# The stage between two layers: earlier exponential, group masks, one matching for all tiles, values inside the projections

**Profile.** The page is one execution under the profiler, slowest core; times in us unless marked ns, Lnnn a source line. Parts: engine busy times, 40 slices in busy tenths (PEclk is TensorE's granted clock), DMA queues, the critical chain, the costliest instruction groups (busy, mean ns, idle before and its releaser), DMA issues. The chain is left out here.

```text
span 2300.1 us, 43203 instructions
## 1 busy us (share of the span) xinstructions
PE 1939.4 (84%) x17023; PEld 1252.2 (54%) x17023; DVE 1805.8 (79%) x2804; ACT 1202.0 (52%) x1546; POOL 1015.8 (44%) x883
## 2 busy tenths in 40 slices
PE   3499999998999999899689997757989999886777
PEld 3267777776677777777455554432235555432323
DVE  6489999999999999999387776677865655567882
ACT  4577666666666666666234342501445555453345
POOL 2456666666666667664210001617750000036650
PEclk9799999999999999999899998956999999999898
DMA  4399998999999999999830000217126545523230
GB/s 131 99 169 173 175 171 159 172 162 169 166 166 164 172 159 173 168 169 168 201 149 0 0 0 19 83 54 188 43 56 140 144 121 129 146 59 93 85 90 31
DMA packets 750407, 282.68 MB, mean 123 GB/s; under 512 B 683234, under 2 KB 738582, under 8 KB 748554
## 3 DMA queue, kind: packets, MB, share of 16 engines
q1 hardware_dynamic: 737930, 254.89, 56.3%
q0 software_dynamic: 12288, 25.21, 3.8%
HBM read 82.64 MB, written 46.33 MB: 56 GB/s over the span
## 5 line engine op out<-in xcount | busy, mean ns | idle before, releaser
L708 DVE TENSOR_TENSOR a_rows<-a_probs,a_rows 128x1024 f16<-128x1024 f32 x272 | 526.9, 1975 | 5.5 <-ACT a_rows L755 4.9
L1605 DVE TENSOR_REDUCE s_pmax<-s_MX 128x1 f32<-128x512 f32 (+3 forms) x640 | 365.4, 606 | 179.6 <-PE s_MX L1389 85.8
L747 ACT ACTIVATE a_probs<-a_S,a_negmax 128x1024 f32<-128x1024 f32 (+7 forms) x384 | 316.6, 862 | 323.8 <-DVE a_negmax L693 168.6
L1535 ACT ACTIVATE s_PT<-s_ST 128x1024 f32<-128x1024 f32 (+3 forms) x320 | 278.7, 895 | 363.0 <-PE s_ST L1408 202.1
L625 PE MATMUL a_S<-k_part,acc 128*128 128x512 f16 (+3 forms) x1920 | 386.9, 350 | 11.5 <-ACT a_probs L747 6.0
L644 PE MATMUL a_O<-v_part,x 128*128 128x129 f16 x4368 | 280.3, 226 | 44.4 <-DVE a_out L702 33.0
L1386 PE MATMUL s_MX<-s_ks,s_qs 102*128 102x512 bf16 (+3 forms) x640 | 227.3, 375 | 98.9 <-DVE s_pmax L1605 77.9
L1282 POOL DMA_INDIRECT xT<-ye,take x128 | 131.0, 1023 | 405.6 <-DMA ye<-s_res 322.5
L644 PEld LDWEIGHTS a_O<-v_part,x 128*128 128x128 f16 x4368 | 268.9, 101 | 54.3 <-DVE a_out L702 40.3
L691 DVE TENSOR_REDUCE a_piecemax<-a_S 128x1 f32<-128x1024 f32 (+7 forms) x256 | 252.4, 986 | 42.8 <-PE a_S L625 31.1
L755 ACT CAST a_rows<-a_probs 128x1024 f16<-128x1024 f32 x272 | 271.8, 1048 | 18.1 <-DMA x<-a_rows 11.1
(11 more groups left out here) (205 smaller groups left out, 3195.2 us busy)
## 6 DMA issues: line engine op xcount, KB each, us to landing
xe<-zeros SPq DMA_DIRECT2D x8, 1024.0 KB, 16.8
s_rows<-xe SPq DMA_DIRECT2D x32, 256.0 KB, 3.1
ye<-s_res SPq DMA_DIRECT2D x32, 256.0 KB, 2.2
s_qs<-qd SPq DMA_DIRECT2D x96, 64.0 KB
s_wg<-in_gate SPq DMA_DIRECT2D x32, 192.0 KB, 3.3
s_wu<-in_up SPq DMA_DIRECT2D x32, 192.0 KB, 3.8
s_wd<-in_down SPq DMA_DIRECT2D x32, 192.0 KB, 4.2
s_ks<-kd SPq DMA_DIRECT2D x18, 256.0 KB, 9.2
```

The source lines that it names most:

```text
L708: v.tensor_tensor(rows[:, n % NR, HALF:], probs[:, n % NP, :], rows[:, n % NR, 0:HALF], ALU.subtract).then_inc(s["rows_low"], 1)
L747: ins = act.activation(probs[:, n % NP, here], S[USE["piece", n] % NS][:, here], ACT.Exp, bias=negmax[:, u % 4, e:e + 1])
L1535: act.activation(PT[:, u % 2, 2 * pr:2 * pr + 2, q0:CH], ST[pr][:, :, q0:CH], ACT.Exp).then_inc(s["exp_done"], 1)
L1605: ins = v.tensor_reduce(pmax[:, j % 2, hd, tt, r:r + 1], MX[n % 2][:, 0:w], AX.X, ALU.max)
```

**Timings so far.**

| what | value |
|---|---|
| time, 3 runs | median 2305.47 us (2302.45 to 2309.74) |
| profiled execution | 2301.88 us, its span 2300.1 us |
| busy, whole span | PE 84%, DVE 79%, ACT 52%, POOL 44% |
| first instruction of the stage on VectorE | 1428.1 us |
| first indirect store of the next block | 1545.1 us |
| granted TensorE clock, 1458 to 1490 us | 1.00 |
| granted TensorE clock, 1510 to 1520 us (value tiles) | 0.50 |
| VectorE L1172, value add, 16 times | 424 ns each |

**Reference program.**

```python
q, k, v = proj(Wq, bq), proj(Wk, bk), proj(Wv, bv)      # each x @ W + bias, x normalised
attn = softmax(mask(q @ k.T / 4 + alibi))
ctx = attn @ v                                          # then ctx @ Wo + bo
...
probs = softmax(xf @ router_weight)                     # [2048, 64]
topw, topi = top_k(probs, 8)
topw = topw / topw.sum(-1, keepdims=True)
pos = place of this (token, choice) among those of its expert, in order of tokens
valid = pos < CAP                                       # CAP = 128
xe[expert, pos] = xf[token]                             # dropped where not valid
...
out[token] += valid * ye[expert, min(pos, CAP - 1)] * weight
```

**Patch.** The exponential of the router's softmax stands behind the first projection on ScalarE, not the sixth. The masks are summed by groups of four tiles, so that three steps are left of the running sum, and TensorE adds the masks inside a group with matmuls of its own. The matching of choices is done for all 16 tiles in three instructions, in bf16 (places are bounded at 128 first), and the comparison stands ahead of the wait for the places. The value tiles are made between the projections, two after each from the second on, and copied by ScalarE; the places come after the twelfth projection. The value bias leaves the values and is added to the turned attention output, where softmax weights sum to one.

```diff
--- before.py
+++ after.py
@@ -970,7 +970,7 @@
         sem = lambda n: ctx.enter_context(nc.semaphore("p1_" + n))
         w = {n: sb("w1" + n, [P, KT, D]) for n in "qkv"}
         wr = sb("w1r", [P, KT, E])
-        bq, bk, bv = sb("bq", [P, KT]), sb("bk", [P, KT]), sb("bv", [P, D])
+        bq, bk = sb("bq", [P, KT]), sb("bk", [P, KT])
         bqs = sb("bqs", [P, KT])
         qf = sb("qf", [P, 4, CH])
         parts = sb("parts", [P, 2, KT, 3, N], BF16)
@@ -979,11 +979,12 @@
         prob, prob2 = sb("prob", [P, NT, E]), sb("prob2", [P, NT, E])
         rmax, rsum = sb("rmax", [P, NT]), sb("rsum1", [P, NT])
         top, idx, idxf = sb("top", [P, NT, TOPK]), sb("idx", [P, NT, TOPK], U32), sb("idxf", [P, NT, TOPK])
-        mask, seen = sb("mask1", [P, NT, E], BF16), sb("seen", [P, NT, E], BF16)
+        mask = sb("mask1", [P, NT, E], BF16)
+        fours, seen = sb("fours", [P, NC, E]), sb("seen", [P, NC, E], BF16)
         before, ones = sb("before", [P, P], BF16), sb("ones_bf", [P, P], BF16)
         beforef, eid = sb("beforef", [P, P]), sb("eid", [P, E])
-        pos = prob
-        hit, hit2 = sb("hit", [P, TOPK, E]), sb("hit2", [P, TOPK, E])
+        pos = sb("pos1", [P, NT, E], BF16)
+        hit = sb("hit", [P, NT, TOPK, E], BF16)
         posk, valid = sb("posk", [P, NT, TOPK]), sb("valid", [P, NT, TOPK])
         tk = sb("tk", [P, NT, TOPK])
         TP = [ps(f"TQ{i}", [P, 4, P]) for i in range(2)]
@@ -996,6 +997,10 @@
         s = {n: sem(n) for n in names.split()}
         block = ctx.enter_context(nc.Block())
 
+        def VALUES_AT(n):
+
+            return range(2 * (n - 1), 2 * n) if 1 <= n <= NT // 2 else range(0)
+
         def part_of(n, j):
 
             i = n % NC
@@ -1008,7 +1013,6 @@
             sp.dma_start(wr[:], io["router"].rearrange("(k p) n -> p k n", p=P)).then_inc(s["w_in"], 16)
             sp.dma_start(bq[:], io["bq1"]).then_inc(s["w_in"], 16)
             sp.dma_start(bk[:], io["bk1"]).then_inc(s["w_in"], 16)
-            sp.dma_start(bv[:], io["bv1"].rearrange("(a n) -> a n", a=1).broadcast_to([P, D])).then_inc(s["w_in"], 16)
             sp.dma_start(beforef[:], io["before"]).then_inc(s["w_in"], 16)
             sp.dma_start(eid[:], io["expert_ids"]).then_inc(s["w_in"], 16)
             for a, dst in enumerate((mem.qd, mem.kd)):
@@ -1054,36 +1058,47 @@
                     ins = pe.transpose(TP[t // 2 % 2][:, 2 * (t % 2) + j, :], l1.xn[:, t, P * j:P * (j + 1)], mem.ident[:])
                 if t % 2:
                     ins.then_inc(s["turned"], 1)
-            pe.wait_ge(s["w_in"], 9 * 16)
+            pe.wait_ge(s["w_in"], 8 * 16)
             pe.wait_ge(s["t_out"], NT // 2)
             for t in range(NT):
                 for j in range(KT):
                     ins = pe.matmul(LP[:, t, :], mem.xT[:, j, P * t:P * (t + 1)], wr[:, j, :], start=(j == 0), stop=(j == KT - 1))
             ins.then_inc(s["logits_done"], 1)
-            n = 0
-            for a, name in enumerate("qk"):
-                for m in range(KT):
-                    for i in range(NC):
-                        if n >= 3:
-                            pe.wait_ge(s["p_out"], n - 2)
-                        for j in range(KT):
-                            ins = pe.matmul(MP[n % 3][:], w[name][:, j, P * m:P * (m + 1)], mem.xT[:, j, CH * i:CH * (i + 1)],
-                                            start=(j == 0), stop=(j == KT - 1))
-                        ins.then_inc(s["proj_done"], 1)
-                        n += 1
-
-            pe.wait_ge(s["mask_ready"], 1)
-            for t in range(NT):
-                ins = pe.matmul(LP[:, t, :], before[:], mask[:, t, :], start=True, stop=(t == 0))
-                if t:
-                    ins = pe.matmul(LP[:, t, :], ones[:], seen[:, t, :], start=False, stop=True)
-            ins.then_inc(s["pos_done"], 1)
-            for t in range(NT):
+            def places():
+
+                pe.wait_ge(s["mask_ready"], 1)
+                for t in range(NT):
+                    g, r = t // TPC, t % TPC
+                    ins = pe.matmul(LP[:, t, :], before[:], mask[:, t, :], start=True, stop=(t == 0))
+                    for e in range(r):
+                        ins = pe.matmul(LP[:, t, :], ones[:], mask[:, TPC * g + e, :], start=False, stop=(g == 0 and e == r - 1))
+                    if g:
+                        ins = pe.matmul(LP[:, t, :], ones[:], seen[:, g, :], start=False, stop=True)
+                ins.then_inc(s["pos_done"], 1)
+
+            def project(n):
+                a, m, i = n // (KT * NC), n // NC % KT, n % NC
+                if n >= 3:
+                    pe.wait_ge(s["p_out"], n - 2)
+                for j in range(KT):
+                    ins = pe.matmul(MP[n % 3][:], w["qk"[a]][:, j, P * m:P * (m + 1)], mem.xT[:, j, CH * i:CH * (i + 1)],
+                                    start=(j == 0), stop=(j == KT - 1))
+                ins.then_inc(s["proj_done"], 1)
+
+            def values(t):
                 if t >= 2:
                     pe.wait_ge(s["v_free"], t - 1)
                 for j in range(KT):
                     ins = pe.matmul(VALUES[t % 2], mem.xT[:, j, P * t:P * (t + 1)], w["v"][:, j, :], start=(j == 0), stop=(j == KT - 1))
                 ins.then_inc(s["v_done"], 1)
+
+            for n in range(2 * KT * NC):
+                project(n)
+                if n >= 1:
+                    for t in VALUES_AT(n):
+                        values(t)
+                if n == 11:
+                    places()
 
         @block.scalar
         def _(act):
@@ -1094,7 +1109,7 @@
                 for j in range(KT):
                     ins = act.copy(dst[:, j], tp[:, j])
                 ins.then_inc(s["t_out"], 1)
-            act.wait_ge(s["w_in"], 9 * 16)
+            act.wait_ge(s["w_in"], 8 * 16)
             act.mul(bqs[:], bq[:], float(HD) ** -0.5).then_inc(s["bias_ready"], 1)
             act.wait_ge(s["bias_ready"], 1)
 
@@ -1113,7 +1128,10 @@
                                bias=bias[:, m:m + 1], scale=scale).then_inc(s["p_out"], 1)
                 if n:
                     middle(n - 1)
-                if n == 5:
+                for t in VALUES_AT(n):
+                    act.wait_ge(s["v_done"], t + 1)
+                    act.copy(mem.v1[:, t, :, 0:HD], VALUES[t % 2].rearrange("p (h d) -> p h d", d=HD)).then_inc(s["v_free"], 1)
+                if n == 0:
                     act.wait_ge(s["shifted"], 1)
                     act.activation(prob[:], prob[:], ACT.Exp).then_inc(s["exped"], 1)
             middle(2 * KT * NC - 1)
@@ -1131,7 +1149,7 @@
             for t in range(NT):
                 v.tensor_scalar(l1.xn[:, t, :], mem.x[:, t, :], mv[:, t, 0:1], rstd[:, t:t + 1],
                                 ALU.subtract, ALU.mult).then_inc(s["xn_ready"], 1)
-            v.wait_ge(s["w_in"], 9 * 16)
+            v.wait_ge(s["w_in"], 8 * 16)
             own(v.tensor_copy(before[:], beforef[:]))
 
             v.wait_ge(s["logits_done"], 1)
@@ -1152,25 +1170,23 @@
                 own.t.n += 2
             v.wait_ge(s["dve"], own.t.n)
             own(v.tensor_scalar(mask[:], prob2[:], 0.0, None, ALU.is_lt))
-            own(v.tensor_copy(seen[:, 1, :], mask[:, 0, :]))
-            for t in range(2, NT):
-                own(v.tensor_tensor(seen[:, t, :], seen[:, t - 1, :], mask[:, t - 1, :], ALU.add))
+            own(v.tensor_reduce(fours[:], mask[:].rearrange("p (g a) e -> p g e a", a=TPC), AX.X, ALU.add))
+            own(v.tensor_copy(seen[:, 1, :], fours[:, 0, :]))
+            for g in range(2, NC):
+                own(v.tensor_tensor(seen[:, g, :], seen[:, g - 1, :], fours[:, g - 1, :], ALU.add))
             v.sem_inc(s["mask_ready"], 1)
 
+            own(v.tensor_copy(idxf[:], idx[:]))
+            eids = eid[:].rearrange("p (a b e) -> p a b e", a=1, b=1).broadcast_to([P, NT, TOPK, E])
+            own(v.tensor_tensor(hit[:], eids, idxf[:].rearrange("p t (k a) -> p t k a", a=1).broadcast_to([P, NT, TOPK, E]),
+                                ALU.is_equal))
             own(v.tensor_reduce(rsum[:], top[:], AX.X, ALU.add))
             own(v.reciprocal(rsum[:], rsum[:]))
             own(v.tensor_tensor(top[:], top[:], rsum[:].rearrange("p (t a) -> p t a", a=1).broadcast_to([P, NT, TOPK]), ALU.mult))
-            own(v.tensor_copy(idxf[:], idx[:]))
             v.wait_ge(s["pos_done"], 1)
-            own(v.tensor_copy(pos[:], LP[:]))
-            for t in range(NT):
-                own(v.tensor_tensor(hit[:], eid[:].rearrange("p (a e) -> p a e", a=1).broadcast_to([P, TOPK, E]),
-                                    idxf[:, t, :].rearrange("p (k a) -> p k a", a=1).broadcast_to([P, TOPK, E]), ALU.is_equal))
-                own(v.tensor_tensor(hit2[:], hit[:], pos[:, t, :].rearrange("p (a e) -> p a e", a=1).broadcast_to([P, TOPK, E]), ALU.mult))
-                own(v.tensor_reduce(posk[:, t, :], hit2[:], AX.X, ALU.add))
-                v.wait_ge(s["v_done"], t + 1)
```

(22 more changed lines are left out.)

**Outcome.** Run time went down by 0.83%.

Over all runs the kernel took 2286.16 us (2281.33 to 2293.19, 4 runs) against 2305.92 us before (2302.45 to 2309.74, 4 runs): 19.8 us less. The ratio is 0.9917, with a 95% interval of 0.9895 to 0.994. The profiled execution after took 2293.19 us (span 2291.4 us), the slowest of the four. So the two profiles lie only 8.7 us apart: the stage is 21.2 us shorter, but the profile after comes to it 5.4 us later, through code that the change leaves as it was, and takes 7.1 us longer behind it.

The account below looks back on a forecast made before the run. The stage between two barriers was taken to bound the kernel: its end at about 1516 instead of 1543.5 gains 27 us, perhaps 0.5 us given back later, the stream only shifting; forecast 2279 us, 2269 to 2289 in 8 of 10 cases.

Parts of the forecast that it names:

- the stage: Work between the layers, between two barriers: predicted to end about 1516 against 1543.5 us, 27 us less, passed on to the kernel.
- finding the places for all tiles at once: VectorE: match about 9 to 10.5 us ahead; behind the counting matmuls bounded copy 1.2, product 4.5 to 9, sum 8.5.
- The early exponential and the group masks: Exponential 10 us earlier, mask sums ending near 1475 instead of 1498 us; VectorE then waits 10 us for the counting matmuls.
- that the match runs beside the projections for nothing: Match done by 1486 us; TensorE's twelve projections and sixteen value tiles end near 1493, the counting matmuls about 1496.
- a stall of GpSimd by the product: Beside the last four projections: GpSimd ends near 1508 us, later if the bf16 product stalls it; no size given.
- VectorE's chain: VectorE's work in the stage, through copy, product, sum and small operations after the counting matmuls: ends at 1513 to 1517 us.
- GpSimd with its stores: Last four projections, 2.2 us each on GpSimd, end near 1508 us; stores need some 6 us more: 1514 to 1518.
- The closing instructions: VectorE's small operations after the sum, at the end of its work in the stage: 2.3 us.
- The end of the kernel: Stream behind the stage: eight context copies, now two instructions each, give back perhaps 0.5 us at the end.

**Why the prediction held its range, and which of its steps were wrong.**

Predicted were 2279 us, 2269 to 2289; measured 2286.16 us. The stage was to lose 27 us and lost 21.2; the measured gain over all runs is 19.8 us. A range of 10 us to either side held a forecast that was 7 us too fast; the steps below miss almost all the same way, so it was its width that saved it. The chances, 0.96 for faster and 0.02 for same, fit only the direction: the interval of the ratio, 0.9895 to 0.994, lies below 1. If faster is to mean at least 2%, then neither the measured 0.8% nor the forecast itself, 1.2% below 2305.92 us, is that.

**The main cause of the gain: finding the places for all tiles at once.** Behind the counting matmuls VectorE had 16 rounds of match, product, sum and value add; now it has one product of 4.95 us and one sum of 8.69 us there, and the match stands ahead. The counting (the matmuls that number the choices of each expert) itself starts 70.2 us after the stage's start in both kernels; from there to the first indirect store it takes 25.6 instead of 46.9 us. With match, product and sum put back tile by tile in float32 behind the places, the stage took 109.7 us instead of 95.8 (before: 117.0), and the kernel 2298.8 us: 13.9 of the stage's 21.2 us, net of what the long match costs. The other 7.3 us are there without the batch, and nearly all of them lie in the counting, which starts at 63.0 us there; no run puts the value adds back alone. This step was right, and its sizes nearly so: a match of 9 to 10.5 us measured 8.69, a product of 4.5 to 9 measured 4.95, a sum of 8.5 measured 8.69.

**The early exponential and the group masks: rightly seen as waited away.** They bring the masks 20 us forward, and VectorE then waits 11.8 us for the places (10 predicted). With the exponential alone put back where it was, the masks came 17 us later and the stage grew by 2.0 us, net of the hold that the match, then late too, no longer puts ahead of the counting. The group masks were not put back alone.

**The step that failed: that the match runs beside the projections for nothing.** The prediction let the counting start 65 us into the stage, by twelve projections and sixteen value tiles on TensorE; it started at 70.2. It named a stall of GpSimd by the product, and none by the match. The match does it, and worse: one of GpSimd's subtractions of 1.15 us took 9.28 us, ScalarE waited 5.94 us for it, TensorE 4.75 us for ScalarE, and TensorE's granted clock, 1.00 until then, was 0.91 over the 10 us with the wait and 0.75 over the 10 us behind it. With the match's expert numbers read from PSUM, and the match still 8.69 us long, the subtraction took 1.16 us, the counting started at 63.2 us and the stage took 88.7 us: the hold cost 7.1 us, more than the 5.8 us by which the forecast of the stage was off. The Trainium skill has this in "SBUF — State Buffer", section "Who interferes with whom": "A DVE instruction with two SBUF inputs contends with a GpSimd instruction that reads SBUF". By that rule the traces agree at four places of this case: match and product hold GpSimd up (9.28 and 5.33 us for a subtraction of 1.15), the match with one input in PSUM does not (1.16 us), nor does the sum of 8.69 us (1.15 us). They also show a case outside that sentence: beside the instruction that makes the masks, with one input in SBUF, a subtraction took 1.61 us.

**What sets the end changed hands, as half predicted.** I gave VectorE's chain (85 to 89 us into the stage) and GpSimd with its stores (86 to 90) about the same end. It is the stores: SyncE, which waits for them, had to wait 40.7 us more for the others at the closing barrier before the change, and waits 0.2 us after it. With the counting matmuls put behind the seventh projection, 19 us sooner, the stage shrank by only 2.5 us. GpSimd's last subtraction was to end near 80 us and ended at 89.3. By an estimate from the rows that is 7.1 us for the match, 4.2 us for the product (5.33 instead of 1.15 us, the stall that the prediction named and did not size), less 2 us because without the hold TensorE reaches the counting at 63.2 us and not at 65. From there to the first store it took 6.5 us, where the stores were forecast at some 6. The value tiles between the projections are part of that balance: put behind all projections, they end the stage themselves, at 97.6 us instead of 95.8.

**The closing instructions were mis-sized.** 2.3 us were taken from the kernel before; they took 4.1 us (1520.47 to 1524.58), since GpSimd still subtracts beside the first two, which took 1.23 and 1.14 us instead of 0.22 and 0.29.

**The end of the kernel was mis-sized too.** The eight pairs of activations that stand for one copy each, and add the value bias, were to give back 0.5 us; with them the end of the kernel, from the last product with the values on, took 20.4 to 21.2 us in six profiles, against 17.6 us before and 18.5 us with a single copy and no bias. The last waits of TensorE for ScalarE grow only from 0.72 and 0.81 to 0.97 and 1.07 us, but the last projection then takes 3.75 us against 1.97, at a mean granted clock of 0.58 over that stretch against 0.78 with the single copy and 0.87 before. That the activations bring the clock down is what the profiles suggest; the times alone, 2.3 us less with the single copy, lie inside the spread of the runs. Stage and end together are 21.2 less about 3, so 18 us, and the interval of the measured gain, 14 to 24 us, holds it. The other 4 us that the profile after lost behind the stage are not put down to the change, since two variants with the same work there lost none of them.

**What to carry to other kernels.**

When VectorE's small instructions are batched into one long one, look at what GpSimd does meanwhile: a VectorE instruction with both operands in SBUF held a GpSimd subtraction for as long as it lasted, up to 8.7 us, and everything that hung on GpSimd waited; the other way round, short VectorE instructions waited for each subtraction. One operand of the long instruction in PSUM was enough to part them here, at no cost in its length. And a chain that is shortened ahead of a wait gains next to nothing (2.0 us for 17 here) until the one that is waited for is moved: ask, before counting, which engine comes last at the barrier after the change.

**What the runs showed of the hardware that was not expected.**

- A comparison of 8192 float32 elements takes 8.69 us whether one operand is in PSUM or both are in SBUF; only the second form stretched a GpSimd subtraction beside it from 1.16 to 9.28 us.
- Short VectorE instructions of 128x128 beside GpSimd's back-to-back subtractions took 1.06 to 1.27 us instead of 0.22 to 0.29: casts and scalar operations with one operand as well as those with two tensors. Not every form: behind the long match, while GpSimd made up the subtraction that it had held, a sum and a reciprocal took their usual 0.29 and 0.25 us, and the product of two tensors behind them 0.52 instead of 0.29. In the kernel before, the 14 additions of masks, 0.98 us each, ran beside the same subtractions.
- The bf16 product with a broadcast operand ran at 0.60 ns an element, the float32 match at 1.06. The bf16 sum over groups of four, with its elements 64 apart, took 1.97 us for 1024 elements, the one over adjacent elements 8.69 us for 8192: 1.92 against 1.06 ns an element.
- At the end of the kernel 0.3 us more of waiting in each of two waits went together with a last projection at 3.75 instead of 1.97 us, in six profiles against two.
